# Order of a two-layer gated cross-attention kernel: layer norm 3's turn and Q 1 ahead of three V 1 products, and two products by 1/den placed behind the merge and behind layer norm 4's statistics

## Chip, cores and metric

One core of one Trainium2 chip. The metric is device microseconds of one execution; the kernel before has a median of 450.06 us over 3 runs (448.95 to 451.23).

## The reference, cut to what matters

Sixteen elements, each with 128 tokens of width 128 and a context of 120 rows, go through four residual layers. `x` is the running sum, `ctx` the context:

```python
x = x + tanh(gx[0]) * xattn0(layernorm(x), ctx)   # 16 heads of 64; inner layer norms; clip, softmax
x = x + tanh(gf[0]) * ffn0(layernorm(x))          # per-channel relu units
x = x + tanh(gx[1]) * xattn1(layernorm(x), ctx)   # 16 heads of 8; key strides 1, 2, 4, 8
x = x + tanh(gf[1]) * ffn1(layernorm(x))          # top-2 of 16 experts, plus a shared expert

# inside xattn0, for every head
out = softmax(clip(q @ k.T * scale)) @ v          # the kernel divides by the sum afterwards
# inside xattn1
Q = dec @ Wq.T + bq;  K = enc @ Wk.T + bk;  V = enc @ Wv.T + bv
```

## The kernel before, in words

The sixteen elements are worked on in four groups of four (`GB = 4`, `G = 4`). A group passes through three stages: `n_...` (layer norms and turns ahead of attention 0), `a_...` (attention 0, feed-forward 0) and `b_...` (the rest of the way: residual 2, attention 1, the experts). The program is software-pipelined: one pass runs the `a` steps of group t+1, the `b` steps of group t and the `n` steps of group t+2 together. A first pass has no `b` steps, three passes have `a` and `b` (called passes 1, 2 and 3 here), and a tail has `b` alone.

The order is written out by hand: `steps()` and `end_steps()` (line 362 on) yield names of steps, and every engine walks the same list and issues its own share of each step. Within an engine nothing overtakes; between engines, semaphores hold an instruction until its input is there. `bankN_full` counts how often TensorE has filled PSUM bank N, `bankN_moved` how often it has been emptied. The bank of each product comes from a table: `STEP_B_BANKS` (line 191) gives the banks 5, 6 and 7 to residual 2's product (`down2`), K 1, V 1, the turn of layer norm 3 (`("xT", 1)`) and Q 1 in the order in which they use them, so that a product waits until the one named ahead of it in the same bank has been moved out.

The steps that the change touches, with their lines:

- `a_k` i: one of eight key products of attention 0, three matmuls of 480 columns (L1129, L1130, L1133); the copy out is on ACT, or on DVE for i = 2, 4, 6 (L743).
- `b_v1` b: V 1 of one element, three matmuls (L1315 to L1317). `b_vd` b: DVE takes it out of the bank (two copies L836, two masked products L837 and L841) and frees the bank.
- `b_ln3_stats`, `b_ln3`: statistics of residual 2 on DVE (L702, L781), 1/sqrt on POOL (L612, L614), normalization on DVE (L787). `b_turn3`: TensorE turns the result (four transposes, L1136), ACT writes its rounded part (L1042), DVE the remainder and frees the bank (L665). `b_q1`: Q 1 from both parts (L1129, L1130, L1133 on `xt_hi`), biased by ACT (L1076).
- `b_scores` 0: the first scores of attention 1 (L1330).
- `a_rden` b, `a_norm` b: DVE takes 1/den (L754), SP sends it to DRAM and back spread over the partitions (`rb`), and DVE multiplies the attention's output by it (L760). Two buffers `rb` take turns. `a_wo` b needs `a_norm` b.
- `b_merge`: TensorE turns the sum of attention 1 (L1136 on `hid`), DVE multiplies by 1/sum (L883, L886). `b_merge_turn`: TensorE turns it back, ACT adds a bias (L1095). `b_out1`: product with the output weights (L1370), DVE forms residual 3 (L764). `b_ln4_stats`, `b_ln4`, `b_turn4`: layer norm 4 by the same steps as layer norm 3 (lines 702, 781, 612, 614, 787, 1136).

Ahead of the change, `a_norm` 2 stands at the end of the loop over elements, ahead of `b_merge`, and `a_norm` 3 stands ahead of `b_out1`. `b_turn3` stands behind three V 1 products and their moves.

Of the kernel before, what the change touches and what calls it, by code (L numbers as in the profile page):

```python
# [21 lines left out]
def gated_layers(nc, x, ctx_rows, g_xattn, g_ffn, ln_l_w, ln_l_b, ln_c_w, ln_c_b, wq0, wkv0, wo0, bo0,  # L22
# [11 lines left out]
    GB = 4  # L34
# [24 lines left out]
    with es:  # L59
        def sb(name, shape, dt=F32):  # L60
            return es.enter_context(nc.sbuf_tensor(name, shape, dt))
# [77 lines left out]
        k1 = sb("k1", [P, ROWS])  # L139
# [4 lines left out]
        def part(n):  # L144
            taken[0] += n
            return hid_flat[:, taken[0] - n:taken[0]]

        kmask = part(GB * KHALF).rearrange("p (b n) -> p b n", b=GB)
        q1, mix_u, mix_n, mix_t = part(TOK), part(TOK), part(TOK), part(TOK)
# [34 lines left out]
        def use(name, bank, uses=uses, count=count):  # L184
            uses[name] = (bank, count[bank])
            count[bank] += 1
# [1 line left out]

        up4_order = [("up4", i) for i in [*range(EB - 2), *range(EB, EB + 2 * SB)]] + ["dT"] + [("up4", i) for i in range(EB - 2, EB)]

        STEP_B_BANKS = [("down2", 6), ("k1", 5), (("v1", 0), 7), (("v1", 1), 6), (("v1", 2), 5), (("v1", 3), 7),
                        (("xT", 1), 6), ("q1", 5)]

        use("a_xT", 0)
        use("a_cT", 1)
# [17 lines left out]
        use("s2", 4)  # L213
        for name, bk in STEP_B_BANKS:
            use(name, bk)
# [20 lines left out]
        def tail_use(name, bank):  # L236
            use(name, bank, tail_uses, tail_count)

        for name, bk in STEP_B_BANKS:
            tail_use(name, [3, 4, 0, 1][name[1]] if name[0] == "v1" else bk)  # L240
# [16 lines left out]
        def in_tail(t):  # L257
            return isinstance(t, int) and t == G - 1
# [29 lines left out]
        def wait_moved(eng, name, t):  # L288

            k, n = place(name, t)  # L290
            wait_at_least(eng, moved[k], n + 1)

        def wait_all_moved(eng, names, t):

            last = {}
            for name in names:
                table = tail_uses if in_tail(t) and name in tail_uses else uses
                k, n = table[name]
                if k not in last or n > table[last[k]][1]:
                    last[k] = name  # L300
            for name in last.values():
                wait_moved(eng, name, t)

        def scores1(t, b):

            k = 2 if in_tail(t) and b % 2 else 5
            return ps[:, k:k + 2, :]
# [27 lines left out]
        def wait(eng, name, t, k):  # L335

            wait_at_least(eng, sems[name], t * per[name] + k)
# [24 lines left out]
        def steps():  # L362


            yield from [("a_xb",), ("n_load",)]
            for i in range(EARLY_Q, PAIRS):
                yield ("a_q", i)
            yield from [("a_k", 0), ("a_k", 1), ("b_down2",), ("b_ln3_stats",), ("a_k", 2), ("b_ln3",), ("b_k1",), ("b_kmask",), ("a_k", 3)]
            yield from [("b_v1", 0), ("b_vd", 0), ("a_k", 4), ("b_v1", 1), ("b_vd", 1), ("b_v1", 2), ("b_vd", 2), ("b_turn3",)]
            yield from [("a_k", 5), ("a_k", 6), ("b_q1",), ("a_k", 7), ("b_v1", GB - 1)]  # L370
            yield from [("b_scores", 0), ("b_shift", 0), ("b_vd", GB - 1), ("a_scores", 0)]
            yield from [("a_exp", 0, 0), ("a_exp", 0, 1), ("a_exp", 0, 2), ("b_exp", 0), ("a_exp", 0, 3), ("a_v", 0), ("a_vc", 0)]
            for b in range(GB):
                if b > 0:
                    yield from [("a_scores", b), *[("a_exp", b, c) for c in range(4)]]
                yield from [("b_probs", b), ("a_clamp", b), ("b_sums", b)]
                if b + 1 < GB:
                    yield from [("a_v", b + 1), ("a_vc", b + 1)]
                else:
                    yield ("n_turn",)  # L380
                if b == 0:
                    yield ("a_late", 0)
                yield ("a_den", b)
                if b + 1 < GB:
                    yield from [("b_scores", b + 1), ("b_shift", b + 1)]
                yield ("b_mix", b)
                yield from [("a_rden", b), ("a_av", b)]
                if b < 3:
                    yield [("n_norm_stats",), ("n_norm",), ("a_late_up2",)][b]
                if b > 0:  # L390
                    yield ("a_norm", b - 1)
                if b + 1 < GB:
                    yield ("b_exp", b + 1)
            yield from end_steps()

        def end_steps():
            yield from [("b_merge",), ("a_wo", 0, 0), ("b_merge_turn",), ("n_affine",), ("a_wo", 0, 1), ("a_norm", 3), ("b_out1",), ("b_ln4_stats",)]
            yield from [("n_split", 0), ("a_wo", 1, 0), ("a_wo", 1, 1), ("a_wo", 2, 0), ("a_wo", 2, 1), ("b_ln4",), ("a_wo", 3, 0), ("a_wo", 3, 1)]
            yield from [("a_c3t",), ("n_q", 0), ("b_turn4",), ("n_q", 1), ("b_gate",)]
            for i, name in enumerate(up4_order):  # L400
                if i == 2:
                    yield from [("n_q", 2), ("b_gate_turn",)]
                yield ("b_dT",) if name == "dT" else ("b_up4", name[1])
            yield from [("a_x1",), ("b_bc", 0), ("b_bc", 1), ("a_late", 1), ("a_late", 2)]
            yield from [("b_down4", EB + j) for j in range(SB)]
            for i in range(EB):
                yield ("b_down4", i)
                if i + 2 < EB:
                    yield ("b_bc", i + 2)
                if i == 0:  # L410
                    yield ("a_ln2",)
                if i == 2:
                    yield from [("a_turn2",), ("a_c3",), ("a_gather",)]
                if i == 3:
                    yield from [("a_s2",), *[("a_up2", j) for j in range(UNITS)]]
                if i > 4:
                    yield ("a_g2", i - 5)
            yield from [("n_split", 1), ("a_late", 3), *[("a_g2", i) for i in range(3, 6)], ("b_out",), ("a_g2", 6), ("a_g2", 7)]
# [24 lines left out]
        def run(eng, pieces):  # L443


            def schedule(order, groups):
                for name, *more in order:
                    t = groups[name[0]]
                    if t is not None and name in pieces and not (name in SETUP and groups["b"] is not None):
                        pieces[name](t, *more)  # L450

            schedule([("n_norm_stats",), ("n_norm",), ("a_setup",), ("n_turn",), ("n_affine",), ("n_split", 0), ("n_split", 1), *[("n_q", i) for i in range(EARLY_Q)], ("a_weights",)], {"n": 0, "a": 0, "b": None})
            schedule(steps(), {"n": 1, "a": 0, "b": None})
            for t in range(G - 1):
                schedule(steps(), {"n": t + 2 if t + 2 < G else None, "a": t + 1, "b": t})
            schedule(tail_steps(), {"n": None, "a": None, "b": G - 1})
# [669 lines left out]
        def _(pe):  # L1126
# [192 lines left out]
            def b_scores(t, b):  # L1319
                if b == 0:  # L1320
                    wait(pe, "kmask_ready", t, 2)
                    wait_all_moved(pe, ["q1", ("xT", 1)] + [("v1", i) for i in range(GB if in_tail(t) else GB - 1)], t)
                before = b - 1 if in_tail(t) else b
                if before > 0:
                    wait(pe, "shifted", t, before)
                for h in range(2):
                    if b > 0 and not in_tail(t):
                        wait_moved(pe, ("p1T", b - 1, h), t)
                    r = slice(64 * h, 64 * h + 64)
                    last = pe.matmul(scores1(t, b)[:, h, 0:KHALF], q1[r, b * N:(b + 1) * N], kmask[r, b, :], start=True, stop=True)  # L1330
                last.then_inc(sems["s1_done"], 1)
# [83 lines left out]
            def b_down4(t, i):  # L1415
# [7 lines left out]
                if i == EB - 1:  # L1423
# [4 lines left out]
                     a_den, "a_av": a_av, "a_wo": a_wo, "a_turn2": a_turn2, "a_s2": a_s2,  # L1428
                     "b_down2": b_down2, "a_c3t": a_c3t, "b_k1": b_k1, "b_turn3": b_turn3, "b_q1": b_q1, "b_v1": b_v1, "b_scores":
                     b_scores, "b_probs": b_probs, "b_mix": b_mix, "b_merge": b_merge, "b_merge_turn": b_merge_turn, "b_out1":  # L1430
                     b_out1, "b_turn4": b_turn4, "b_gate": b_gate, "b_gate_turn": b_gate_turn, "b_up4": b_up4, "b_dT": b_dT,
                     "b_bc": b_bc, "b_down4": b_down4})
# [30 lines left out]
```

## Time and profile before

| | |
|---|---|
| median of 3 runs | 450.06 us (448.95, 450.06, 451.23) |
| the profiled execution | 450.19 us, span 448.5 us |
| TensorE matmul busy | 380.2 us, 85% of the span |
| VectorE (DVE) busy | 286.4 us, 64% |
| ScalarE (ACT) busy | 230.1 us, 51% |
| GpSimd (POOL) busy | 78.2 us, 17% |
| mean granted TensorE clock | 0.951 |

The span is what the hardware profiler saw between the first and the last instruction; 1.7 us of the execution's own time lie around it. TensorE busy time counts matmuls whose ends are modelled, so 85% is not 85% of its peak. A line such as `[2.10 <-DVE vd L841]` says that the engine sat idle for 2.10 us ahead of the instruction, and that a DVE instruction of line 841 writing `vd` ended the wait.

### The profile page before, as it was taken

Reading aid. Unit: us, or ns where it says so; the run is one execution under the profiler, and the core shown is the slowest. Engines: PE = TensorE matmul, PEld = TensorE weight load, DVE = VectorE, ACT = ScalarE, POOL = GpSimd, SP = SyncE. Lnnn points to the kernel's source line nnn. Section 1 sums busy time; section 2 is a strip of 40 time slices with the busy share of each in tenths; the row PEclk is TensorE's granted clock in tenths of the full one; section 3 lists DMA queues with packets and bytes.
Section 4 is the critical chain, followed back from the end, with each engine's and each line's share of the span. In section 5 each row is a group of like instructions: output and inputs, shape, how many; then the busy total and the mean of one; then the engine's idle time right before and its main releaser. Section 6 shows DMA issues by size and latency. Waiting matters only on the chain.

```text
span 448.5 us, 8786 instructions
## 1 busy us (share of the span) xinstructions
PE 380.2 (85%) x3427; PEld 306.3 (68%) x3427; DVE 286.4 (64%) x863; ACT 230.1 (51%) x396; POOL 78.2 (17%) x144
## 2 busy tenths in 40 slices
PE   0699987889999999699999998899988956675696
PEld 0487886667879777577788677678786745354475
DVE  3726745857996567767975567577865676762433
ACT  2567636726765548366555646467634452342240
POOL 3841004130200123402001040400001224000100
PEclk9999999989999999989999999999999998785599
DMA  6731230100122000201121000001220000000000
GB/s 187 218 77 42 66 88 22 47 0 2 52 76 69 1 1 23 70 0 51 49 73 25 1 23 25 0 2 50 72 74 0 1 0 24 0 1 0 2 0 23
DMA packets 19776, 17.26 MB, mean 38 GB/s; under 512 B 5512, under 2 KB 17432, under 8 KB 19608
## 3 DMA queue, kind: packets, MB, share of 16 engines
q1 hardware_dynamic: 19736, 16.71, 13.7%
q8 instruction: 27, 0.44, 0.4%
q14 instruction: 13, 0.11, 0.1%
HBM read 15.53 MB, written 1.18 MB: 37 GB/s over the span
## 4 chain that ended last, share of the span: by engine, by line
PE 56%; DVE 22%; DMA 7%; ACT 5%; issue 5%; SPq 2%; POOL 1%; DVEq 0%
PE ps L1129 7%; PE ps L1421 7%; PE ps L1136 7%; PE ps L1133 6%; PE ps L1130 6%; PE ps L1259 5%; DVE g L804 4%; DMA rb<-rden_rows 4%; PE ps L1330 3%; PE ps L1220 3%; PE ps L1237 3%; PE ps L1248 3%; DVE mx L858 2%; DVE p L871 2%; DVE b_nrm L787 2%
## 5 line engine op out<-in xcount | busy, mean ns | idle before, releaser
L612 POOL TENSOR_TENSOR b_rs<-b_mv,eps 128x4 f32<-128x4 f32 x12 | 3.1, 259 | 233.7 <-DVE b_mv L781 233.7
L1421 PE MATMUL ps<-down_w,hid 128*128 128x128 f32 x320 | 42.5, 282 | 0.6 <-ACT hid L1110 0.6
L1421 PEld LDWEIGHTS ps<-down_w,hid 128*128 128x128 f32 x320 | 38.1, 191 | 6.8 <-issue 4.1
L1037 ACT COPY qT<-ps 128x512 f32<-128x512 f32 x32 | 18.7, 586 | 39.8 <-PE ps L1248 39.8
L1031 ACT ACTIVATE probs<-ps 120x512 f32<-120x512 f32 x64 | 33.2, 603 | 7.9 <-PE ps L1220 7.9
L858 DVE TENSOR_REDUCE mx<-ps 128x4 f32<-128x480 f32 (+1 forms) x64 | 20.7, 386 | 25.5 <-PE ps L1330 25.4
L956 DVE TENSOR_TENSOR hid<-ps,hid 128x512 f32<-128x512 f32 x32 | 21.6, 685 | 18.4 <-PE ps L1413 18.4
L1220 PE MATMUL ps<-qT,kT 64*120 64x128 f32 x512 | 31.9, 274 | 0.2 <-DVE kT L743 0.2
L1220 PEld LDWEIGHTS ps<-qT,kT 64*120 64x120 f32 x512 | 29.3, 180 | 3.7 <-issue 3.7
L1259 PE MATMUL ps<-wo_s,qT 128*128 128x128 f32 x256 | 30.6, 276 | 1.1 <-DVE qT L760 1.1
L1110 ACT ACTIVATE hid<-ps 128x512 f32<-128x512 f32 x40 | 23.9, 598 | 14.2 <-PE ps L1133 11.9
L1248 PE MATMUL ps<-probs,v 120*64 120x128 f32 x512 | 30.9, 273 | 0.0
L1259 PEld LDWEIGHTS ps<-wo_s,qT 128*128 128x128 f32 x256 | 29.4, 192 | 1.4 <-DVE qT L760 1.3
L760 DVE TENSOR_TENSOR qT<-qT,rb 128x1024 f32<-128x1024 f32 x16 | 19.3, 1207 | 16.1 <-DMA rb<-rden_rows 16.1
L749 DVE TENSOR_SCALAR probs<-probs 120x512 f32<-120x512 f32 x64 | 25.3, 422 | 6.6 <-ACT probs L1031 4.8
L1248 PEld LDWEIGHTS ps<-probs,v 120*64 120x64 f32 x512 | 28.3, 137 | 0.8 <-issue 0.8
L1017 ACT COPY qT<-ps 128x512 f32<-128x512 f32 x32 | 18.5, 599 | 17.9 <-PE ps L1133 16.2
L1347 PEld LDWEIGHTS ps<-hid,vd 120*64 120x64 f32 x256 | 15.2, 147 | 13.2 <-issue 9.1
L1347 PE MATMUL ps<-hid,vd 120*64 120x128 f32 x256 | 19.3, 297 | 4.1 <-ACT hid L1086 4.1
L787 DVE TENSOR_SCALAR b_nrm<-xs,b_mv,b_rs 128x128 f32<-128x128 f32 x48 | 16.2, 399 | 8.4 <-POOL b_rs L614 8.4
L1042 ACT CAST xt_hi<-ps 128x512 fp32r<-128x512 f32 x8 | 4.7, 586 | 31.8 <-PE ps L1136 31.8
L1136 PE MATMUL ps<-ident,b_nrm 128*128 128x128 f32 x48 | 8.3, 299 | 14.8 <-DVE b_nrm L787 8.4
(222 smaller groups left out, 913.0 us busy)
## 6 DMA issues: line engine op xcount, KB each, us to landing
rb<-rden_rows SPq DMA_DIRECT2D x32, 256.0 KB, 3.8
c_in<-in_ctx_dram SPq DMA_DIRECT2D x8, 240.0 KB, 3.7
x_in<-in_x_dram SPq DMA_DIRECT2D x4, 256.0 KB, 3.2
kT<-in_L_xattn_Wkv_dram SPq DMA_DIRECT2D x1, 1024.0 KB, 8.6
hid<-in_L_ffn_w_dram SPq DMA_DIRECT2D x2, 512.0 KB, 5.3
out_dram<-xs SPq DMA_DIRECT2D x4, 256.0 KB, 2.4
kT<-in_L_xattn_Wq_dram SPq DMA_DIRECT2D x1, 512.0 KB, 6.6
wo_s<-in_L_xattn_Wo_dram SPq DMA_DIRECT2D x1, 512.0 KB, 7.1
```

The lines of the kernel that those rows point to most:

```text
L749: dve.tensor_scalar(probs[:, c], probs[:, c], EXP_LOW, EXP_HIGH, ALU.max, ALU.min).then_inc(sems["p_ready"], 1)
L858: last = dve.tensor_reduce(by_heads(mx[:], i), by_keys(s, i), AX.X, ALU.max)
L1031: act.activation(probs[:, c], bank(("s", b, c))[0:S].rearrange("p (i n) -> p i n", i=4), ACT.Exp, scale=DH ** -0.5).then_inc(moved_of(("s" ...
L1129: pe.matmul(dst, hi, rhi, start=True, stop=False)
L1130: pe.matmul(dst, lo, rhi, start=False, stop=False)
L1133: return pe.matmul(dst, hi, rlo, start=False, stop=True)
L1136: return pe.transpose(dst, src, ident[0:rows, 0:rows])
L1220: last = pe.matmul(bank(("s", b, c + s))[0:S, i * N:(i + 1) * N], kT[r, pair, rows], qT[r, pair, b * N:(b + 1) * N], start=True, stop=True)
L1248: last = pe.matmul(bank(("av", b, i))[64 * s:64 * s + 64, a * N:(a + 1) * N], v0[:, b % 2, h * DH:(h + 1) * DH], p_of(h), start=True, stop ...
L1259: last = pe.matmul(bank("wo")[:, b * D:(b + 1) * D], qT[:, i, b * N:(b + 1) * N], wo0_s[:, i, :], start=(b == 0 and i == 0), stop=(b == GB ...
L1347: last = pe.matmul(bank("mix")[64 * h:64 * h + 64, b * N:(b + 1) * N], vd[:, b, k, h, :], p1T[:, h, k * N:(k + 1) * N], start=(k == 0), st ...
L1421: last = pe.matmul(bank("down4")[:, b * D:(b + 1) * D], hid[:, i, b * N:(b + 1) * N], down_w[:, i, :], start=(i == EB and b == 0), stop=(i ...
```

## The change

Four edits. The list of `steps()` yields `b_turn3` and `b_q1` earlier, ahead of V 1 of elements 1 to 3. The table of banks follows that order: `("xT", 1)` comes ahead of `("v1", 1)` in bank 6, and V 1 of elements 2 and 3 both lie in bank 7. `a_norm` 2 goes from the end of the loop to behind `b_merge_turn` and `n_affine`, and `a_norm` 3 from ahead of `b_out1` to behind `b_ln4_stats`. `b_scores` 0 waits for the move of V 1 of element 1 (the last in bank 6 now) in place of all the V 1 moves ahead of it.

```diff
-        STEP_B_BANKS = [("down2", 6), ("k1", 5), (("v1", 0), 7), (("v1", 1), 6), (("v1", 2), 5), (("v1", 3), 7),
-                        (("xT", 1), 6), ("q1", 5)]
+        STEP_B_BANKS = [("down2", 6), ("k1", 5), (("v1", 0), 7), (("xT", 1), 6), ("q1", 5), (("v1", 1), 6),
+                        (("v1", 2), 7), (("v1", 3), 7)]
...
-            yield from [("b_v1", 0), ("b_vd", 0), ("a_k", 4), ("b_v1", 1), ("b_vd", 1), ("b_v1", 2), ("b_vd", 2), ("b_turn3",)]
-            yield from [("a_k", 5), ("a_k", 6), ("b_q1",), ("a_k", 7), ("b_v1", GB - 1)]
+            yield from [("b_v1", 0), ("a_k", 4), ("a_k", 5), ("b_turn3",), ("b_vd", 0), ("a_k", 6), ("b_q1",), ("b_v1", 1), ("b_vd", 1)]
+            yield from [("a_k", 7), ("b_v1", 2), ("b_vd", 2), ("b_v1", 3)]
             yield from [("b_scores", 0), ("b_shift", 0), ("b_vd", GB - 1), ("a_scores", 0)]
...
-                if b > 0:
+                if b in (1, 2):
                     yield ("a_norm", b - 1)
...
-            yield from [("b_merge",), ("a_wo", 0, 0), ("b_merge_turn",), ("n_affine",), ("a_wo", 0, 1), ("a_norm", 3), ("b_out1",), ("b_ln4_stats",)]
+            yield from [("b_merge",), ("a_wo", 0, 0), ("b_merge_turn",), ("n_affine",), ("a_norm", 2), ("a_wo", 0, 1), ("b_out1",), ("b_ln4_stats",), ("a_norm", 3)]
...
-                    wait_all_moved(pe, ["q1", ("xT", 1)] + [("v1", i) for i in range(GB if in_tail(t) else GB - 1)], t)
+                    wait_all_moved(pe, ["q1", ("xT", 1), ("v1", 1)], t)
```

TensorE, from V 1 of element 1 to the turn of layer norm 3, as a difference (`vo` are the V 1 weights, `c_f` and `c_g` the turned context and its strided copy, `cn` and `wkv` operands of `a_k`, `b_nrm` the normalized input of the turn):

```order
-L1315 MATMUL ps<-vo,c_f 120x128 [waits bank6_moved]
-L1316 MATMUL ps<-vo,c_g 120x128
-L1317 MATMUL ps<-vo,c_g 90x128
-L1315 MATMUL ps<-vo,c_f 120x128 [waits bank5_moved]
-L1316 MATMUL ps<-vo,c_g 120x128
-L1317 MATMUL ps<-vo,c_g 90x128
+L1129 MATMUL ps<-cn_hi,wkv_hi 128x480 [waits bank0_moved]
+L1130 MATMUL ps<-cn_hi,wkv_lo 128x480
+L1133 MATMUL ps<-cn_lo,wkv_hi 128x480
 L1136 MATMUL ps<-ident,b_nrm 128x128 [waits bank6_moved,b_normed]
 L1136 MATMUL ps<-ident,b_nrm 128x128 x3
```

Two V 1 products have left the place ahead of the turn, and `a_k` 5 has come there; the wait for bank 6 is now one for `down2`, which was moved long before.

TensorE, the last products ahead of the first scores of attention 1 (`hid` holds Q 1 and the masked keys), as a difference:

```order
 L1316 MATMUL ps<-vo,c_g 120x128
 L1317 MATMUL ps<-vo,c_g 90x128
-L1330 MATMUL ps<-hid 128x450 [waits bank6_moved,bank7_moved,bank5_moved,kmask_ready]
+L1315 MATMUL ps<-vo,c_f 120x128 [waits bank7_moved]
+L1316 MATMUL ps<-vo,c_g 120x128
+L1317 MATMUL ps<-vo,c_g 90x128
+L1330 MATMUL ps<-hid 128x450 [waits bank6_moved,bank5_moved,kmask_ready]
 L1330 MATMUL ps<-hid 128x450
```

V 1 of element 3 now stands right behind V 1 of element 2 and waits for the move of that one out of bank 7.

VectorE at the end of a pass, before:

```order
L754 RECIPROCAL a_f<-ps 128x128 [waits bank4_full]
L760 TENSOR_TENSOR qT<-qT,rb 128x2x4x128 [waits bank3_moved,bank2_moved,rb0_loaded]
L883 RECIPROCAL rsum<-sums 128x64 [waits sums_ready]
L886 TENSOR_TENSOR hid<-ps,rsum 128x512 [waits bank5_full,rsum_ready]
L760 TENSOR_TENSOR qT<-qT,rb 128x2x4x128 [waits bank3_moved,bank2_moved,rb1_loaded]
L764 SCALAR_TENSOR_TENSOR xs<-ps,gates,xbias 128x512 [waits xbias_ready,bank5_full]
```

and with the change:

```order
L883 RECIPROCAL rsum<-sums 128x64 [waits sums_ready]
L886 TENSOR_TENSOR hid<-ps,rsum 128x512 [waits bank5_full,rsum_ready]
L760 TENSOR_TENSOR qT<-qT,rb 128x2x4x128 [waits bank3_moved,bank2_moved,rb0_loaded]
L764 SCALAR_TENSOR_TENSOR xs<-ps,gates,xbias 128x512 [waits xbias_ready,bank5_full]
L702 BN_STATS b_stat<-xs 128x6 [waits bank5_moved]
L702 BN_STATS b_stat<-xs 128x6 x3
L779 MEMSET wait_cell 128x1 [waits b_bn]
L781 BN_AGGR b_mv<-b_stat 128x2 x4
L760 TENSOR_TENSOR qT<-qT,rb 128x2x4x128 [waits bank3_moved,bank2_moved,rb1_loaded]
L665 TENSOR_TENSOR lat_lo<-a_f,lat_hi 128x512 [waits a_hi]
```

The merge (L886) no longer has `a_norm` 2 ahead of it in DVE's queue, and residual 3 (L764) no longer has `a_norm` 3 ahead of it. POOL's and SP's lists are as before.

## Rows read from the trace of the kernel before

**Rows 1.** The page's chain of waits: share of the span by engine.

```profile
PE 56%; DVE 22%; DMA 7%; ACT 5%; issue 5%; SPq 2%; POOL 1%; DVEq 0%
```

**Rows 2.** Waits of TensorE: us in total, times, longest.

```profile
PE ps L1136 <- DVE vd L841: 6.3, 3, 2.1
```

**Rows 3.** Timeline, pass 3, residual 2 to first scores: start, duration, instruction, idle before.

```profile
278.10 1.16 PE L1287 MATMUL ps<-wout_s,g 128*128 128x128 f32 x8 [1.27 <-DVE g L804]
...
282.39 0.38 PE L1315 MATMUL ps<-vo,c_f 128*120 128x128 f32 x2
...
282.78 1.69 DVE L787 TENSOR_SCALAR b_nrm<-xs,b_mv,b_rs 128x128 f32<-128x128 f32 x4 [0.87 <-POOL b_rs L614]
...
285.35 0.24 DVE L836 COPY vd<-ps 120x16 f32<-120x16 f32 x2
...
285.96 0.63 PE L1136 MATMUL ps<-ident,b_nrm 128*128 128x128 f32 x4 [2.10 <-DVE vd L841]
...
288.00 0.50 PE L1129 MATMUL ps<-xt_hi,qk_hi 128*128 128x512 f32 x1
...
288.80 0.38 PE L1129 MATMUL ps<-cn_hi,wkv_hi 128*128 128x480 f32 x1
...
289.45 0.38 PE L1315 MATMUL ps<-vo,c_f 128*120 128x128 f32 x2
...
289.89 0.38 PE L1317 MATMUL ps<-vo,c_g 128*90 128x128 f32 x2
290.20 1.02 PE L1330 MATMUL ps<-hid 64*128 64x450 f32 x4
```

**Rows 4.** The same stretch of passes 1 and 2, ends only; a window with granted clock.

```profile
85.66 1.16 PE L1287 MATMUL ps<-wout_s,g 128*128 128x128 f32 x8 [0.42 <-DVE g L804]
...
98.95 1.03 PE L1330 MATMUL ps<-hid 64*128 64x450 f32 x4
...
181.54 1.16 PE L1287 MATMUL ps<-wout_s,g 128*128 128x128 f32 x8 [1.27 <-DVE g L804]
...
190.00:192.00 2.00, 2.00 (x7) 1.68 (x6) 0.69 (x1) 1.12 (x2) 0.00 (x0) 0.50 0.00 0
...
194.83 1.02 PE L1330 MATMUL ps<-hid 64*128 64x450 f32 x4
```

**Rows 5.** Timeline, pass 2, end of the pass: merge, residual 3, layer norm 4.

```profile
233.14 0.66 PE L1136 MATMUL ps<-ident,hid 128*128 128x128 f32 x4
...
233.50 1.22 DVE L760 TENSOR_TENSOR qT<-qT,rb 128x1024 f32<-128x1024 f32 x1 [1.94 <-DMA rb<-rden_rows]
...
235.22 0.69 DVE L886 TENSOR_TENSOR hid<-ps,rsum 128x512 f32<-128x512 f32 x1
235.97 0.66 PE L1136 MATMUL ps<-ident,hid 128*128 128x128 f32 x4 [1.28 <-DVE hid L886]
...
237.40 1.16 PE L1370 MATMUL ps<-vo,hid 128*128 128x128 f32 x8
...
238.39 5.52 PE L1259 MATMUL ps<-wo_s,qT 128*128 128x128 f32 x48
...
239.02 0.74 DVE L764 SCALAR_TENSOR_TENSOR xs<-ps,gates,xbias 128x512 f32<-128x512 f32 x1
...
241.17 0.56 POOL L612 TENSOR_TENSOR b_rs<-b_mv,eps 128x4 f32<-128x4 f32 x1 [28.84 <-DVE b_mv L781]
```

**Rows 6.** The merge in passes 1 and 3: TensorE's turn and DVE's product.

```profile
137.27 0.66 PE L1136 MATMUL ps<-ident,hid 128*128 128x128 f32 x4
...
138.66 0.69 DVE L886 TENSOR_TENSOR hid<-ps,rsum 128x512 f32<-128x512 f32 x1
...
327.77 0.65 PE L1136 MATMUL ps<-ident,hid 128*128 128x128 f32 x4
...
329.99 0.69 DVE L886 TENSOR_TENSOR hid<-ps,rsum 128x512 f32<-128x512 f32 x1
```

**Rows 7.** The page's groups: busy, mean ns of one, idle before.

```profile
L612 POOL TENSOR_TENSOR b_rs<-b_mv,eps 128x4 f32<-128x4 f32 x12 | 3.1, 259 | 233.7 <-DVE b_mv L781 233.7
```

## Prediction, on record before the changed kernel ran

> **What bounds the kernel now.** I read the chain of waits first. It lies on TensorE for 56% of the span and on DVE for 22% [rows 1], so TensorE is the resource, and time is to be had where it stands still for another engine. The list of TensorE's waits comes next: one entry is 2.1 us long in each of the three passes and names the turn of layer norm 3, waiting for DVE's `vd` of line 841 [rows 2]. That is exactly the place of the first half of the change. The timeline of that stretch shows why: DVE normalizes from 282.78 for 1.69 us, so the input of the turn is there at 284.47, but the turn starts only at 285.96, after DVE has moved V 1 of element 1 out of bank 6 (start 285.35) [rows 3]. The turn waits 1.4 us for a bank and not for data.
>
> The second half is read from the end of a pass. TensorE's turn for the merge starts at 233.14 and its results could be taken 0.70 later, at 233.84 (its 0.66 and a hand-over of 0.04, the order of the 0.06 that DVE's 235.22 + 0.69 and TensorE's 235.97 show). DVE takes them at 235.22, as it stands in `a_norm` 2, which waited 1.94 us for the DMA that brings `rb` [rows 5]. TensorE in turn waits 1.28 us for that merge. So a DMA that only attention 0's output projection needs is on the way of attention 1's output.
>
> The durations are of one execution of 450.19 us, 0.13 above the median of 450.06; the sum is made against 450.19.
>
> **The end of a pass: -3.60 us.** With `a_norm` 2 behind it, the merge's product on DVE starts when its input is there: 233.84 in place of 235.22 in pass 2, a shift of 1.38. In pass 1 it is 137.27 + 0.70 = 137.97 in place of 138.66, 0.69; in pass 3 327.77 + 0.69 = 328.46 in place of 329.99, 1.53 [rows 5, 6]. The turn back, ACT's bias and the product of L1370 follow on TensorE's path and move by the same amounts. TensorE has eight matmuls of L1259 between the two turns, about 0.9 us at the pitch of the 48 that take 5.52, and they fit into the 0.75 that DVE's 0.69 and the hand-over last, plus the turn's own 0.4; I take nothing for them. Sum 3.60.
>
> What is moved still has to run. `a_norm` 2 (1.22) now runs from 234.53 while ACT and TensorE work on the bias and on L1370. In pass 2 that product starts at 237.40 - 1.38 = 236.02 and residual 3 follows 1.21 later, at 237.23; `a_norm` 2 ends at 235.75, so it is covered. Residual 3 gains more than TensorE does, 1.79 (239.02 to 237.23), since `a_norm` 3's own wait for DMA is no longer ahead of it. `a_norm` 3 then stands behind the statistics, which take 2.15 from the start of residual 3 to POOL's start (239.02 to 241.17): it begins near 239.3 and ends near 240.5. The projection's matmuls that need it are the last 16 of the 48; with the block starting at 237.01 they come at 237.01 + 32/48 x 5.52 = 240.7 [rows 5]. It is covered by 0.2 us; if that cover is gone, the wait is what is missing. Its `rb` had been there by 238 before, and SP's list is unchanged, so DMA does not decide. No queue of SP or POOL is passed by.
>
> The statistics of layer norm 4 go on to POOL, and `a_norm` 3, with both inputs in SBUF, now runs just then. The row at 241.17 shows POOL's first small instruction taking 0.56 where the mean of twelve is 0.26 [rows 5, 7]: something held it up, and a DVE instruction of that kind (L665) ran beside it. So layer norm 4's chain may be up to 1.22 later in each pass, of which the additional gain of residual 3 (0.41 in pass 2, 0.17 in pass 3) and the products between hide most. Bounds: 0, and 1.0 over three passes. I take 0.15, nearer the lower end, because TensorE has the projection and the context's turn ahead of it there.
>
> The Trainium skill, "SBUF — State Buffer", section "Who interferes with whom", says that a VectorE instruction with two SBUF inputs contends with a GpSimd instruction that reads SBUF, and that the one that starts first holds the port pair for its whole duration. By that rule alone POOL would stand behind the full 1.22 of `a_norm` 3 each time, and the sum would be some 0.3 worse than mine. The 0.56 of the row agrees with the rule.
>
> **Layer norm 3 to the first scores: -0.28 us at full clock.** The stretch from residual 2's product to the first scores took 12.10 in pass 3, and 13.29 in passes 1 and 2 [rows 3, 4]. The difference of 1.19 is the clock: behind the wait, the granted clock of pass 2 was 0.50 (1.2 GHz), where pass 3 stayed at 2.4 GHz.
>
> The new stretch, step by step, at the times of pass 3:
>
> - TensorE does K 1, V 1 of element 0 and `a_k` 4 as before, up to 282.39, then `a_k` 5 (0.65, as from 288.80 to 289.45) up to 283.04. The turn waits for its data: 284.47 + 0.06 = 284.53, 1.43 earlier than before, and TensorE stands for 1.5.
> - From the turn to Q 1 are 2.04 (285.96 to 288.00), through ACT and DVE. That chain is unchanged, so Q 1 starts at 286.57. DVE's copy of `a_k` 4 fits in while TensorE and ACT work. TensorE has one product fewer to do in these 2.04, so it now stands there for its 0.65 and the little it waits today, about 0.9.
> - Q 1 takes 0.80 and V 1 of element 1 and `a_k` 7 0.65 each: V 1 of element 2 starts at 288.68 (with one hand-over between kinds).
> - V 1 of element 2 has its last result 0.82 after its start (289.45 to 289.89 + 0.38), DVE takes it 0.04 later, and from DVE's start to TensorE's release are 0.61 (285.35 to 285.96). V 1 of element 3 in the same bank can start at 290.15, where TensorE was free at 289.33: a **new wait** of 0.82. From there to the scores are 0.75 (289.45 to 290.20): 290.90.
>
> That is 0.70 later than the 290.20 of pass 3, in spite of the earlier turn: what the turn gained has been used up by the wait for Q 1's input and by the new wait for bank 7. Against passes 1 and 2, 12.80 is 0.49 less than 13.29 each. Together 0.70 - 0.49 - 0.49 = -0.28, if the clock stays at 2.4 GHz in all three. DVE's maxima wait for these scores, so the shift goes on in full. The dropped waits of `b_scores` 0 cost and gain nothing: V 1 of element 3 is ahead of it in the queue, and in the tail Q 1 comes last anyway.
>
> **The clock: +1.19.** The waits of 2.1 us in two of three passes were followed by the lower level, the 1.27 ahead of residual 2's product was not [rows 3, 4]. The new waits are 1.5 and 0.9 with one turn and one product between, 2.4 together, then 0.8. Each single one lies near the harmless row, the first two together near the harmful one. Per pass the cost is 0 (as pass 3 had) or 1.19 (as pass 2 had). I take one drop in three passes where two were. That the three executions before lie 1.1 us apart each (448.95, 450.06, 451.23) fits drops that come and go between executions, an estimate from these times.
>
> **Sum:** 450.19 - 3.60 + 0.15 - 0.28 + 1.19 = 447.65, forecast **447.6 us**.
>
> **Rivals.** *No drop at all*: 447.65 - 1.19 = 446.5. For it: no wait of 1.5 or less in these rows was followed by the lower level. Against it: two of them stand close together. *Two or three drops*: 448.8 or 450.0. For it: each pass has 3.2 us of waits where it had 2.1 to 2.3. *`a_norm` 3 decides in its new place, which ends slower*: if the merge is not released early (its input or the reciprocal ahead of it is late), residual 3 stays near 239.02, `a_norm` 3 ends near 242.3 in place of 239.1, and the last 16 projections, due at 238.39 + 3.68 = 242.07, wait, with layer norm 4 held up as well, by up to 1.22. The 3.60 are gone and 0.3 to 1.2 in each pass are added: 450.19 - 0.28 + 1.19 + 0.9 to 3.6 = 452.0 to 454.7. It decides once residual 3 starts later than about 238.8. Against it: the turn for the merge ends at 233.8 in the rows, and nothing else is ahead of it. *The change does nothing at the end of a pass*, as TensorE's order or a DMA sets it anyway: 450.19 - 0.28 + 1.19 = 451.1; the 1.28 that TensorE waits for DVE alone speaks against it.
>
> **How the numbers follow.** One drop 0.38, no drop 0.31, two or three drops 0.22, `a_norm` 3 decides 0.05, nothing at the end 0.04. About 0.5% (2.25 us) is what a measurement of this kernel can tell from no change, so faster means below 447.8. The case without a drop lies there, and a little over half of the one with a drop: 0.52. Slower means above 452.3: most of the `a_norm` 3 rival and little else, 0.04. Same: 0.44. The range goes from 445.3 (no drop, and half of the new wait for bank 7 hidden, 446.5 - 3 x 0.41) to 450.2 (three drops, 450.0, and a little of POOL's upper bound).
>
> **What would show it.** In the profile after: the wait of L1136 for `vd` of line 841 is gone, and the turn of layer norm 3 waits some 1.5 us for `b_nrm`; Q 1 waits some 0.9 for `xt_lo`; a new wait of some 0.8 stands ahead of L1315, for `vd` again. From residual 2's product to the first scores are 12.8 us. At the end of a pass L886 has no `a_norm` ahead of it, TensorE's wait for it is near zero, and merge to layer norm 4's turn is shorter by 0.7, 1.4 and 1.5 us. The forecast is wrong if the lower clock level follows the new waits in every pass, if TensorE waits for `a_norm` 3 ahead of the last projections, or if layer norm 4's turn waits for POOL's statistics by more than 0.3.

## The result, and the profile after

| | before | changed |
|---|---|---|
| median, first comparison (4 executions each) | 450.64 us | 445.15 us (444.55 to 451.77) |
| the profiled execution | 450.19 us | 445.33 us |
| ratio, 95% interval | | 0.988, 0.9842 to 0.9918 |
| median, second comparison, chip 15 | 446.27 us (29 executions) | 443.56 us (12 executions) |
| ratio there | | 0.9968, 0.9934 to 1.0002 |

The ratios, here and below, leave out executions that lie more than 1.5% above the fastest of their kernel, among them the one of 451.77, while the medians hold all executions. The first comparison gives 5.5 us less, and its 445.15 lies just below the range of the prediction (445.3 to 450.2); the second, with many more executions, gives 2.7 us and an interval that reaches no change.

The first look goes to the list of waits. Four of TensorE's waits in the changed kernel, us in total, times, longest:

```profile
PE ps L1136 <- DVE b_nrm L787: 12.4, 6, 4.7
...
PE ps L1129 <- DVE xt_lo L665: 4.6, 7, 1.5
...
PE ps L1315 <- DVE vd L841: 1.7, 3, 0.6
...
PE ps L1136 <- DVE hid L886: 0.9, 1, 0.9
```

The wait of the turn for line 841 [rows 2] is gone. Three waits of layer norms for their data have been added to the first line (3 there before), three for the remainder `xt_lo` to the second, and a new one, three times, stands ahead of V 1. The merge is waited for once, in the tail, and no more in a pass.

The timeline of pass 1 of the changed kernel, from residual 2 to the first scores, answers to [rows 3]:

```profile
86.30 1.05 PE L1287 MATMUL ps<-wout_s,g 128*128 128x128 f32 x8
...
90.89 1.70 DVE L787 TENSOR_SCALAR b_nrm<-xs,b_mv,b_rs 128x128 f32<-128x128 f32 x4 [0.87 <-POOL b_rs L614]
...
92.64 0.66 PE L1136 MATMUL ps<-ident,b_nrm 128*128 128x128 f32 x4 [1.34 <-DVE b_nrm L787]
...
94.69 0.51 PE L1129 MATMUL ps<-xt_hi,qk_hi 128*128 128x512 f32 x1 [0.74 <-DVE xt_lo L665]
...
98.22 0.48 PE L1315 MATMUL ps<-vo,c_f 128*120 128x128 f32 x2 [0.57 <-DVE vd L841]
99.06 1.02 PE L1330 MATMUL ps<-hid 64*128 64x450 f32 x4
```

From 86.30 to 99.06 are 12.76 us, where 12.80 were worked out. The three waits are there in their order: 1.34 for the turn's data, 0.74 for Q 1's, 0.57 for bank 7. (The idle time of a row counts from a modelled end. Counted from the pitch of the matmuls ahead, as in the working, the three are 1.50, 0.90 and 0.74, where 1.5, 0.9 and 0.82 were worked out.)

The end of pass 2, which answers to [rows 5]:

```profile
232.20 0.66 PE L1136 MATMUL ps<-ident,hid 128*128 128x128 f32 x4
...
232.97 0.69 DVE L886 TENSOR_TENSOR hid<-ps,rsum 128x512 f32<-128x512 f32 x1 [1.94 <-PE ps L1136]
233.58 1.22 DVE L760 TENSOR_TENSOR qT<-qT,rb 128x1024 f32<-128x1024 f32 x1
233.71 0.66 PE L1136 MATMUL ps<-ident,hid 128*128 128x128 f32 x4
...
235.15 1.16 PE L1370 MATMUL ps<-vo,hid 128*128 128x128 f32 x8
236.14 5.52 PE L1259 MATMUL ps<-wo_s,qT 128*128 128x128 f32 x48
236.34 0.75 DVE L764 SCALAR_TENSOR_TENSOR xs<-ps,gates,xbias 128x512 f32<-128x512 f32 x1 [1.55 <-PE ps L1370]
...
238.34 1.19 DVE L760 TENSOR_TENSOR qT<-qT,rb 128x1024 f32<-128x1024 f32 x1
238.50 1.09 POOL L612 TENSOR_TENSOR b_rs<-b_mv,eps 128x4 f32<-128x4 f32 x1 [27.11 <-DVE b_mv L781]
...
239.67 1.33 POOL L614 TENSOR_TENSOR b_rs<-b_rs,neg_half 128x4 f32<-128x4 f32 x1
241.03 1.12 DVE L787 TENSOR_SCALAR b_nrm<-xs,b_mv,b_rs 128x128 f32<-128x128 f32 x4 [0.90 <-POOL b_rs L614]
...
242.63 0.60 PE L1136 MATMUL ps<-ident,b_nrm 128*128 128x128 f32 x4
```

In these rows the merge on DVE (L886) waits for TensorE and no longer the other way round, neither `a_norm` (L760) waits for a DMA, the 48 projections run in one piece, and layer norm 4's turn (242.63) comes half a microsecond after its input is there (241.03 + 1.12). POOL's two instructions take 1.09 and 1.33, where the rows of before had 0.56 and a mean of 0.26 for the first [rows 5, 7]; that half microsecond hides it.

Cut at the same instructions, the two profiled executions compare as follows:

| stretch | before | changed | difference | forecast |
|---|---|---|---|---|
| start to residual 2's product of pass 1 | 85.66 | 86.30 | +0.64 | 0 |
| residual 2's product to first scores, three passes | 13.29, 13.29, 12.10 | 12.76, 12.87, 14.33 | +1.28 | -0.28 + 1.19 |
| last product of attention 1 (L1347) to output product (L1370), three passes | 6.35, 7.03, 7.18 | 5.72, 5.72, 5.71 | -3.41 | -3.60 |
| rest of the three passes (the forecast is POOL's term) | 226.2 | 226.2 | 0.0 | +0.15 |
| **tail**, residual 2's product to the last matmul | 73.82 | 70.45 | **-3.37** | 0 |

The passes give 2.1 us, where 2.5 were forecast; the tail, whose order the change leaves alone, gives more than that. The start, which the forecast left out too, loses 0.64: from 82.7 to 86.1 us the granted clock was 0.50 there, and 1.00 in before (82.2 to 85.6). (In all fourteen profiles of this document the start takes 84.4 to 86.5.) The tail's window in the two profiles (length; busy time with counts of PE, its weight loads, DVE, ACT, POOL; granted clock; DMA share; GB/s), first of the kernel before:

```profile
371.10:444.92 73.82, 54.65 (x311) 40.56 (x311) 36.91 (x135) 21.48 (x34) 7.10 (x12) 0.77 0.01 2
```

and of the changed one:

```profile
369.62:440.07 70.45, 51.54 (x311) 38.58 (x311) 37.01 (x135) 21.18 (x34) 7.11 (x12) 0.83 0.01 2
```

The counts are the same on every engine, DVE, ACT and POOL are as busy as before, and TensorE's own busy time differs by 3.1 us at a granted clock of 0.77 against 0.83. One row shows it most plainly, the last product of attention 1, first of the kernel before, then of the changed one:

```profile
404.14 1.97 PE L1347 MATMUL ps<-hid,vd 120*64 120x128 f32 x16 [0.77 <-ACT hid L1086]
```

```profile
401.53 1.09 PE L1347 MATMUL ps<-hid,vd 120*64 120x128 f32 x16 [0.82 <-ACT hid L1086]
```

The same sixteen matmuls take 1.97 us at a granted clock of 0.50 (1.2 GHz; window 404 to 408 of before) and 1.09 at 1.00 (2.4 GHz; window 399 to 405 of after).

### The profile page after: what moved, and what is told of

The parts are those of the page before. It is cut to its first block and busy times, and to the rows that moved or that the text cites. A ratio compares the mean times of both kernels' runs of the same rounds, so it can differ in the third digit from the quotient of the medians.

```text
span 443.6 us, 8782 instructions
## 1 busy us (share of the span) xinstructions
PE 377.4 (85%) x3427; PEld 303.8 (68%) x3427; DVE 285.9 (64%) x863; ACT 230.4 (52%) x396; POOL 81.8 (18%) x144
## 5 line engine op out<-in xcount | busy, mean ns | idle before, releaser
L612 POOL TENSOR_TENSOR b_rs<-b_mv,eps 128x4 f32<-128x4 f32 x12 | 5.1, 425 | 228.7 <-DVE b_mv L781 228.7
L1347 PEld LDWEIGHTS ps<-hid,vd 120*64 120x64 f32 x256 | 13.8, 136 | 12.9 <-issue 7.9
L760 DVE TENSOR_TENSOR qT<-qT,rb 128x1024 f32<-128x1024 f32 x16 | 19.2, 1199 | 5.0 <-DMA rb<-rden_rows 5.0
L1347 PE MATMUL ps<-hid,vd 120*64 120x128 f32 x256 | 17.5, 278 | 4.1 <-ACT hid L1086 3.9
L1136 PE MATMUL ps<-ident,p 128*120 128x128 f32 x112 | 16.1, 290 | 4.0 <-ACT p L1081 4.0
```

Of the source, the lines that this page charges most:

```text
L760: dve.tensor_tensor(turned, turned, rb[:, b % 2].rearrange("p (q r) n -> p q r n", q=2), ALU.mult)\
L1136: return pe.transpose(dst, src, ident[0:rows, 0:rows])
L1347: last = pe.matmul(bank("mix")[64 * h:64 * h + 64, b * N:(b + 1) * N], vd[:, b, k, h, :], p1T[:, h, k * N:(k + 1) * N], start=(k == 0), st ...
```

## The experiments

Two theories to begin with. Theory 1: the sums over the passes hold, and the tail's 3.4 us are TensorE's clock, which comes and goes between executions of any order. Theory 2: the change itself brings them. A third came up on the way.

**Each part by itself.** First only the reorder, undoing the norms:

```diff
-                if b in (1, 2):
+                if b > 0:
                     yield ("a_norm", b - 1)
...
-            yield from [("b_merge",), ("a_wo", 0, 0), ("b_merge_turn",), ("n_affine",), ("a_norm", 2), ("a_wo", 0, 1), ("b_out1",), ("b_ln4_stats",), ("a_norm", 3)]
+            yield from [("b_merge",), ("a_wo", 0, 0), ("b_merge_turn",), ("n_affine",), ("a_wo", 0, 1), ("a_norm", 3), ("b_out1",), ("b_ln4_stats",)]
```

> Only the reorder around layer norm 3 and its banks; a_norm 2 and 3 stay where they were. Theory 1 (stage sums hold, and the rest of the measured gain is TensorE's clock in the tail): from residual 2's product to the first scores 12.8 us per pass, 1.2 to 1.6 more in a pass with a drop of the clock; last mix to output product 6.3 to 7.2 as before; time between 449.5 and 451.5, the same as before. Theory 2 (the reorder brings the gain that the sum missed): 447 to 448, with no drop in any pass.

Median 452.49 (447.38 to 454.7; 6 executions), ratio 1.0165 (1.0098 to 1.0231) to a kernel before that had a median of 446.79 on this chip. The profiled execution of 451.93 has 12.85 three times from residual 2 to the scores and no drop of the clock there, 7.33, 7.22 and 6.98 at the end of a pass, and a tail of 75.10. Theory 2 falls as far as it gave the gain to the reorder; the time is 1 us above what theory 1 expected, and the tail is 1.3 longer than that of before.

Then only the norms, with the steps, the table of banks and the wait of `b_scores` as in the kernel before:

> Only a_norm 2 and 3 behind merge and statistics; the order around layer norm 3 as before. Theory 1: last mix to output product 5.7 us in each pass in place of 6.35, 7.03 and 7.18, together -3.4; residual 2 to scores 12.1 or 13.3 as before; 446.5 to 447.5, where the changed kernel has 445.2 by the clock of its tail. Theory 2: 448 or more, as half of the gain is the reorder's.

Median 449.14 (448.55 to 450.5; 6 executions), ratio 1.012 (1.0086 to 1.0154). The time missed what theory 1 expected by 2 us and by itself fits theory 2 (448 or more), and yet the stretches are as theory 1 has them: 5.72 in each pass, 11.99, 13.31 and 13.29 from residual 2 to the scores. The tail is the reason in the profile:

```profile
368.46:443.67 75.21, 56.64 (x311) 42.61 (x311) 37.12 (x135) 21.48 (x34) 7.11 (x12) 0.74 0.01 2
```

Shorter passes and a longer time: a third theory had to be tried (theory 3), that the norms' new places do not pay and the reorder does.

**The new wait taken out of the way.** V 1 of element 3 goes behind the first scores:

```diff
-            yield from [("a_k", 7), ("b_v1", 2), ("b_vd", 2), ("b_v1", 3)]
-            yield from [("b_scores", 0), ("b_shift", 0), ("b_vd", GB - 1), ("a_scores", 0)]
+            yield from [("a_k", 7), ("b_v1", 2), ("b_vd", 2)]
+            yield from [("b_scores", 0), ("b_v1", GB - 1), ("b_shift", 0), ("b_vd", GB - 1), ("a_scores", 0)]
```

> The changed kernel with V 1 of element 3 behind the first scores, so that its wait for bank 7 is no longer ahead of them. If that wait and V 1's 0.65 were on the path: residual 2 to scores 11.4 us in place of 12.8, and 3 to 4.2 us less in all, 441 to 442. If they are only moved (the scores of attention 0 come later by 0.65 and decide): the scores come earlier, but scores to last mix grows by as much, and the time stays at 445.

Median 448.28, spread from 438.47 to 450.84 over 12 executions, ratio, of three of them, 0.9925 (0.9851 to 0.9998). In the profiled one, of 438.47, the stretch is 11.36 to 11.38 as expected, and from the scores to the last product it has grown from 35.54 to 36.25. So of the 1.4 us, some 0.7 were the wait and are gained in each pass; V 1's own 0.65 is only moved. The tail was 69.20 there. The median, above that of before, does not show the gain: nine of the twelve executions lie at 447.58 or more, with a mean granted clock of 0.95 or less, and the other three at 443.67 or less, with 0.96 or more.

**A product into Q 1's wait**, on top of that:

```diff
-            yield from [("b_v1", 0), ("a_k", 4), ("a_k", 5), ("b_turn3",), ("b_vd", 0), ("a_k", 6), ("b_q1",), ("b_v1", 1), ("b_vd", 1)]
-            yield from [("a_k", 7), ("b_v1", 2), ("b_vd", 2)]
+            yield from [("b_v1", 0), ("a_k", 4), ("a_k", 5), ("b_turn3",), ("b_vd", 0), ("a_k", 6), ("a_k", 7), ("b_q1",), ("b_v1", 1), ("b_vd", 1)]
+            yield from [("b_v1", 2), ("b_vd", 2)]
```

> As the one with V 1 of element 3 behind the scores, and a_k 7 ahead of Q 1, in TensorE's wait for the input of Q 1 (0.74 in the changed kernel). If that wait is free time on the path: another 0.65 per pass, residual 2 to scores 10.7 to 10.8, 439 to 440 in all. If the chain through ACT gets later because ACT has the copy of a_k 5 and others ahead: nothing against the one without.

Median 443.82 (437.42 to 445.56; 12 executions), ratio 0.996 (0.9917 to 1.0003). The stretch is 10.77 in passes 2 and 3 (11.39 in pass 1, with a lower clock for part of it): another 0.6, as expected. The time, with a tail of 73.80, is above what was expected by 4 us.

**The changed kernel again.**

> The changed kernel itself, again. Theory 1 (the tail's length is set by where the lower clock level falls in it, and that comes and goes between executions of any order): the tail, from residual 2's product to the end, is anywhere between 69 and 75.5 us (70.5 in its first profile, 73.8 before), and the times are spread over several us, the lowest near 440 and the highest near 452; against the kernel before about 2 us less in the middle. Theory 2 (the change shortens the tail): its tail is 70 to 71 again and the times gather near 445, 5 us less than before.

Median 443.56 (442.63 to 449.93; 12 executions) against 446.27 of before. The profiled execution, 443.31, has 12.86, 12.85 and 14.44 in the first stretch and this tail:

```profile
368.83:438.05 69.22, 50.47 (x311) 37.80 (x311) 37.11 (x135) 21.22 (x34) 7.10 (x12) 0.85 0.01 2
```

The middle is 2.7 us below before, near theory 1's 2; the spread is narrower than it expected, and a tail of 69.22 fits either theory. Seven profiles of the same tail now stand in a row: a granted clock of 0.74, 0.74, 0.77, 0.77, 0.83, 0.85 and 0.85 goes with 75.2, 75.1, 73.8, 73.8, 70.5, 69.2 and 69.2 us. The reorder alone and the norms alone have the longest, the changed kernel and the one with V 1 behind the scores the shortest; the next edit on top of that has 73.8 again, as before. So the change does not go with a short tail in every kernel that holds it.

**A tail with less standing still.** To take the clock out of the comparison, 31 matmuls that nobody reads were put ahead of TensorE's waits in the tail; the output does not depend on them:

```diff
+            def keep_warm(t, n):
+                for _ in range(n if in_tail(t) else 0):
+                    pe.matmul(ps[:, 4, :], wkv_hi[:, 0:P], wkv_hi[:, 0:512], start=True, stop=True)
...
             def norm(t, w):
+                if w == 2:
+                    keep_warm(t, 10)
...
             def b_probs(t, b):
+                keep_warm(t, 6 if b == 0 else 0)
...
             def b_mix(t, b):
+                keep_warm(t, 3 if b > 0 else 0)
...
             def b_merge(t):
+                keep_warm(t, 2)
...
             def b_merge_turn(t):
+                keep_warm(t, 2)
...
             def b_out1(t):
+                keep_warm(t, 2)
```

They are 10, 6, 3 for each of three elements, and three times 2, which makes 31; the expectations below call them 35.

In the changed kernel:

> The changed kernel with 35 matmuls in the tail that nobody reads (V weights into bank 4, ahead of TensorE's waits), so that TensorE stands still less there; the output is unchanged. Theory 1: the lower level in the tail falls from 18 to 34 us to under 12, the tail is 66 to 69.5 and the time 439 to 444 with less spread. Theory 2: the tail stays near 70.5, as its waits for DVE and ACT set it and not the clock.

Median 442.59 (438.05 to 446.71; 12 executions); the tail:

```profile
369.82:438.62 68.80, 56.33 (x342) 41.33 (x342) 36.87 (x135) 21.45 (x34) 7.11 (x12) 0.93 0.01 2
```

In the kernel before:

> The kernel before with the same 35 matmuls. Theory 1: the same tail as the changed kernel with them, 66 to 69.5, so that what remains between the two is the sum over the passes: 1.5 to 3.5 us more than the changed kernel with them. Theory 2: the tail is 3 us longer than that of the changed kernel with them, and the two lie 5 us apart.

Median 444.22 (441.33 to 446.02; 12 executions); the tail:

```profile
372.04:440.76 68.72, 56.23 (x342) 41.34 (x342) 36.87 (x135) 21.39 (x34) 7.10 (x12) 0.93 0.01 2
```

The two tails are the same to 0.1 us, with 31 matmuls more each and 5 us less than the 73.82 of before. What is left between the two kernels is 1.6 us, inside theory 1's 1.5 to 3.5 and far from theory 2's 5, though the two rows of executions overlap. Theory 2, that the tail is shorter by the change, has fallen.

All that had been found, together:

> V 1 of element 3 behind the first scores, a_k 7 ahead of Q 1, and the same 35 matmuls. Theory 1: residual 2 to scores 10.8, scores to last mix 36.2 (35.5 in pass 3), tail 66 to 69.5: 435 to 438, faster than both kernels by more than 2%. Theory 2: 440 to 441, with the tail of 73.8 that the one without them had.

Median 438.10 (436.63 to 439.81; 6 executions), ratio 0.980 (0.9746 to 0.9853) to before: 8.2 us less than before and 5.5 less than the changed kernel on the same chip. The 438.10 is just above the 435 to 438 expected, and whether it is 2% against before, the interval leaves open; against the changed kernel it is 1.2%. The stretch is 10.78 in each of three passes. The tail in the profile was 71.72 at a clock of 0.87, where 66 to 69.5 were expected.

**The two parts apart, with that tail**, four kernels on one chip:

> Only the reorder around layer norm 3, with the 35 matmuls in the tail. Theory 1: 12.8 us (14.3 with a drop) from residual 2 to scores, the end of a pass as before; 444 to 446.5, between the same and 2 us slower than the kernel before with the same matmuls. Theory 3 (the reorder helps, the norms' new place does not, as their first run by itself was slow): 441 to 442.

> Only a_norm 2 and 3 in their new places, with the 35 matmuls in the tail. Theory 1: 5.7 us from last mix to output product in each pass; 439.5 to 441, 3.4 to 5 us less than the kernel before with the same matmuls and less than both edits together: the slow times of the first run by itself (449.1) were its tail of 75.2. Theory 3: 444 or more.

> The changed kernel with the 35 matmuls, again, on the chip of the two others. Theory 1: 442 to 443, 1.5 to 2.5 more than the norms alone, as the reorder costs 0.7 in a pass without a drop. Theory 3: 441 to 442, the same as the reorder alone.

> The kernel before with the 35 matmuls, again, on the same chip: 444 to 444.5 by both theories; the zero of the comparison.

| with the 31 matmuls, 12 executions each | median | range |
|---|---|---|
| neither | 444.57 | 442.69 to 449.29 |
| reorder alone | 445.69 | 444.62 to 448.94 |
| norms alone | 443.25 | 439.87 to 445.94 |
| both | 443.56 | 441.92 to 446.95 |

The order of the medians is theory 1's: the norms gain, the reorder costs, both together lie between. What is clear of the spread is that the reorder alone is the slower: nine of the twelve with the norms alone, and nine of those with both, lie below its fastest (444.62). So theory 3, which had the reorder alone at 441 to 442, has fallen. Neither against the other three is not clear, as its range covers all their medians. The sizes are smaller than expected: 1.3 for the norms where 3.4 to 5 were, and norms alone against both are only 0.3 apart. In the four profiles the end of the three passes adds up to 17.15 with the norms moved (alone and both), and to 19.13 (reorder alone) and 20.35 (neither) without; part of the rest is the clock (the tail of the norms alone was 70.54 at 0.89 in its profile, that of neither 67.87 at 0.93). From residual 2 to the first scores the three passes of the profile of both add up to 41.5, with two drops of the clock, and those of neither to 38.7, also with two; that takes back 2.8 of the 3.2 gained at the end.

**Every execution by its clock.** Each execution has a mean granted clock. The table takes the executions without the 31 matmuls: 86 of the kernel before, on chips 3, 5 and 15, and 16 of the changed one.

| mean granted clock | before, median | changed |
|---|---|---|
| 0.960 and above | 444.4 (40 executions) | 443.3 (8) |
| 0.951 to 0.959 | 448.1 (24) | 445.7 (6) |
| 0.950 and below | 449.9 (22) | 449.93 and 451.77 |

About half of either kernel's executions are in the first row, so the changed order does not have the better clock by much, if at all. At a like clock it is 1.1 to 2.5 us faster in the first two rows, though not all on one chip; the last row has two executions and says little. And 27 of the 86 are at 448.95 or more, where all four of the first comparison were: the kernel before was met in the upper third of its times. (One more execution of it took 551.77 at a mean clock of 0.66 and is left out.)

## Why the prediction was wrong, step by step

- **The end of a pass: right, and the size near.** -3.60 was worked out and -3.41 measured; `a_norm` 2 and 3 are covered, and no projection waits for the second. From the start of the merge's turn to DVE were 0.77 in pass 2 (232.20 to 232.97) and 0.76 in the others, where 0.69 to 0.70 was taken. What the rows of one execution could not show is that the old order is uneven here: the three passes add up to 19.1 to 22.4 in five profiles that have the norms in their old places (20.56 in the one read). DVE's waits for `rb` ahead of `a_norm` 2 and 3 are 0.9 to 2.9 us long in them. With the norms moved it is 5.7 in every pass of nine profiles. So the term lies between 2 and 5.3 from one execution to another.
- **POOL behind `a_norm` 3: seen, at no cost.** Taken at 0.15, measured 0: from output product to layer norm 4's turn are 7.47, 7.47 and 6.77 us before and 7.48, 7.48 and 6.77 after. POOL's first instruction starts at 238.50 and ends at 239.59, just behind the 238.34 + 1.19 of `a_norm` 3. The Trainium skill, "SBUF — State Buffer", section "Who interferes with whom", says that a VectorE instruction with two SBUF inputs contends with a GpSimd instruction that reads SBUF, and that the order of issue decides which of the two is blocked. This trace agrees. The 0.3 beyond the sum that the prediction worked out by that rule alone did not come: layer norm 4's turn still came half a microsecond after its input.
- **Layer norm 3 to the scores: right, wait by wait.** 12.80 worked out, 12.76 to 12.87 measured where the clock stayed up, and the three waits are those that were named. Against a pass at full clock the reorder costs 0.7 us: the old order has 11.99 to 12.15 there in all profiles.
- **The clock in the passes: low in size, and the number by luck.** One drop was forecast and one was there, in pass 3. It cost 1.5 (14.33 against 12.8) where 1.19 was taken: it fell on the products from Q 1 to the scores, which took 5.83 in pass 3 and 4.37 in pass 1. In the six profiles that have this order without further edits in the passes, the stretch drops in one pass (14.33; 14.44), in two (e6 and e11, 14.31 to 14.33) or in none (e1 and e9), so that one was a matter of the execution. The three passes add up to 38.6 to 41.5 in these six and to 37.5 to 38.7 in the five with the old order.
- **The step that failed: the tail was taken as unchanged.** The sum was made against one execution of 450.19 and let everything outside the passes stand. The tail's order did stay, but its time was 3.37 less. The rows were there to be read: the tail ran at a granted clock of 0.77 in the profile of before, far below the passes, and the three times of before were read as drops of 1.1 us within the passes only. A term for the tail belonged into the range: 69.2 to 75.2 us in seven profiles, so up to 4.6 below and 1.4 above the 73.82 taken. Of the 2.32 us between the sum (447.65) and the profiled execution (445.33), the tail is -3.37; the start (+0.64), the two stretches of the passes (+0.37 and +0.19) and POOL (-0.15) take back 1.05.
- **The size of the whole.** 2.5 below the median was forecast. 5.5 were measured in the first four executions, 2.7 in the second comparison, 1.6 and 1.0 with the tail's clock held up. That the first figure is largely the tail's clock fits all profiles and the times by clock; the first four executions of each kernel have one profile, so for the others it is an inference.

What stays open is what sets where the lower level falls in a given kernel. The executions of one kernel cluster (all six of the norms alone between 448.5 and 450.5, ten of twelve of e4 between 442.7 and 445.6), while the kernel before spreads from 441.3 to 453.0. So an edit of the passes can favour a short or a long tail, by a way that no run here shows, and a comparison of medians holds that as well.

## What to carry to other kernels

A sum against one profiled execution needs a term for each stretch that runs below full clock, also where the change touches nothing: read the granted clock stage by stage, and give the stretch its own bounds. A profiled execution can also be a long one of its kernel, as the one of 450.19 was, and more executions tell. Where two kernels differ by under 1%, compare cut at the same instructions in both profiles first, and then the medians of many executions. An instruction that waits for a DMA belongs behind the work of its queue that does not need it, and a product that must wait for the bank of the one ahead of it belongs behind the first work that does not need either.

## What the runs showed of the hardware that was not expected

The same 311 matmuls of the tail, with the same work on the other engines, take 69.2 us at a mean granted clock of 0.85 and 75.2 us at 0.74. 31 matmuls that nobody reads, put into its waits, brought the clock to 0.93 and the tail to 68.8 and below in four profiles of seven (0.87 to 0.89 and 70.5 to 71.7 in the others). The median of the kernel before fell by 2.1 us with this work that nobody needs (446.27 to 444.22), and on another chip by 2.8 (447.38 to 444.57); but the ratios of 0.9975 (0.994 to 1.0009) and 0.9991 (0.9951 to 1.0031) both reach no change, so the gain is not beyond doubt. And a POOL instruction on 128 by 4 elements that takes 0.20 by itself took 1.09 in each of three passes, beside one DVE product with two inputs in SBUF.
